# Cross-attention turned round: keys on the partitions, the maximum kept tile by tile, the sums inverted as columns, three low parts of seven by GpSimd

## The chip, the core and the metric

The kernel runs on one core of one Trainium2 chip. The metric is the device time of one execution in microseconds (us); lower is better. The work of a core is shared by five engines with queues of their own, each served in order: TensorE (PE in the profile, its weight loads PEld), VectorE (DVE), ScalarE (ACT), GpSimd (POOL) and SyncE (SP), which here only issues transfers. They wait for each other through semaphores.

## The reference

One layer of a perceiver: cross-attention, self-attention and a gated feed-forward part, each added to x. Only the first is touched. x is (8, 64, 256): 8 batches of 64 latent rows. ctx is (8, 1601, 256). There are 16 heads of 64.

```python
def _L0_xattn_ref(Q, K, V, WQ, WK, WV, WO, bO):      # Q = layernorm(x), K = V = ctx
    q = (Q @ WQ).reshape(N, ql, HEADS, DK)
    k = (K @ WK).reshape(N, kl, HEADS, DK)
    v = (V @ WV).reshape(N, kl, HEADS, DV)
    compat = jnp.einsum('nqhk,nlhk->nhql', q, k) / math.sqrt(DK)
    weights = jax.nn.softmax(compat, axis=3)
    attn = jnp.einsum('nhqk,nkhv->nqhv', weights, v).reshape(N, ql, HEADS * DV)
    return attn @ WO + bO
```

Keys and values of ctx are never made. The kernel multiplies q by WK's transpose first, so that the scores are (q WK^T) ctx^T, and it multiplies the probabilities with ctx itself and only then with WV.

## The kernel before

A *tile* is two heads of one batch: 2 x 64 = 128 query rows. There are 8 tiles a batch and 64 in all, and one *step* handles one tile. The query rows stand on the 128 partitions and the 1601 keys lie along a row.

Every large product is made from two-part operands: `x_hi` is the value rounded to the fp32r type, `x_lo` the rest, and a product is hi*hi + hi*lo + lo*hi. So every operand made on the chip is split by a copy of ScalarE (the high part) and a subtraction of VectorE (the low part).

A step on TensorE is written out in `step` (line 1060 and on), in this order:

- Four chunks of the scores of the next tile (L1024): 6 matmuls of 400 or 402 columns each into PSUM banks 0 to 3. Between them go 13 transposes of this tile's probabilities (L1009), in groups of 4, 4, 4 and 1 blocks of 128 keys, through two ring banks; ScalarE copies each group out (L447) and VectorE subtracts (L693).
- Two transposes of the tile's output before this one (L1032) and its product with WV (L1039).
- The second product, probabilities times ctx: for each of 13 blocks of keys a matmul of 512 columns (L1117, high part by both parts of ctx) and one of 256 (L1119, low part by the high part of ctx).
- The product of q by WK^T for the tile two on (L1015).

VectorE reduces the scores to a row maximum (L707, L712), ScalarE makes the exponentials with that maximum as bias and sums them in the same instruction (L457, L459), and both scale the output of 128 rows by the reciprocal of the sum (L466, L727). GpSimd only splits ctx for the second product (L352, L357): one batch in each eight steps, into a buffer of two batches. Once a batch the step also holds the 26 transposes of the next batch's ctx (L999), split by L441 and L686. SyncE loads `raw`, the ctx of the next batch, when the one before it has been transposed and split. The order on each engine is fixed by the code; nothing is scheduled at run time.

## Time and profile before

| what | value |
|---|---|
| time, median of 3 runs | 904.51 us (902.86 to 905.43) |
| the profiled execution's own time | 903.82 us |
| its span | 901.7 us |
| TensorE busy | 882.9 us, 98% of the span |
| VectorE, ScalarE, GpSimd busy | 56%, 48%, 13% |

The span is what the profiler saw of one execution, from the first instruction to the last. The 2.1 us between it and that execution's time lie around it. "Busy" is time in which an instruction was in work; a busy TensorE counts its pipelined matmuls until the last result is out, so two neighbours overlap. The chain of waits shows a matmul without that overlap: its rows there add up to the time that TensorE really took.

### The profile page before, as it was taken

How to read it: one execution, taken by the hardware profiler on the slowest of the kernel's cores; microseconds unless marked ns; L12 is line 12 of the kernel's file. 1: busy time of each engine (PE TensorE's matmuls, PEld its weight loads, DVE VectorE, ACT ScalarE, POOL GpSimd, SP SyncE). 2: the span in 40 equal slices, each digit the busy share in tenths (PEclk: the TensorE clock that was granted, in tenths of full speed). 3: DMA queues.
4: the chain of work that ended last, by engine and by line, in shares of the span. 5: the costliest groups of instructions: out<-in, count | busy, mean ns of one | idle time of the engine just before them, and what ended most of it. 6: DMA issues, size and time to landing. Idle time of an engine off the chain costs nothing.

```text
span 901.7 us, 16430 instructions
## 1 busy us (share of the span) xinstructions
PE 882.9 (98%) x6234; PEld 826.8 (92%) x6234; DVE 509.1 (56%) x1028; ACT 433.6 (48%) x975; POOL 119.2 (13%) x49
## 2 busy tenths in 40 slices
PE   6999999999999999999999999999999999999988
PEld 5899999999999999999999999999999999889988
DVE  6645555445555655555555555555446554487785
ACT  5544544445444544454445444544445444455642
POOL 6600021001300040004000400021000000325000
PEclk9999999999999999999999999999999999999999
DMA  7200020002000100001000100020000301050000
GB/s 248 74 1 1 1 73 1 1 1 74 0 0 0 73 0 0 0 11 62 0 0 0 73 0 0 0 73 0 0 0 11 129 1 44 5 175 2 2 2 24
DMA packets 14194, 26.19 MB, mean 29 GB/s; under 512 B 2760, under 2 KB 12240, under 8 KB 13136
## 3 DMA queue, kind: packets, MB, share of 16 engines
q1 hardware_dynamic: 11504, 25.18, 8.1%
q10 hardware_dynamic: 2656, 0.53, 0.3%
q8 instruction: 25, 0.41, 0.2%
q14 instruction: 9, 0.07, 0.0%
HBM read 25.18 MB, written 0.52 MB: 29 GB/s over the span
## 4 chain that ended last, share of the span: by engine, by line
PE 95%; DVE 3%; ACT 1%; issue 1%; DMA 0%; DVEq 0%
PE ps L1024 31%; PE ps L1117 21%; PE ps L1119 11%; PE ps L1009 10%; PE ps L944 8%; PE ps L1015 3%; PE ps L1039 3%; PE ps L999 2%; PE ps L1032 2%; PE ps L1138 1%; PE ps L1315 1%; ACT wp L532 0%; DVE heads L866 0%; PE ps L952 0%; DVE xn L667 0%
## 5 line engine op out<-in xcount | busy, mean ns | idle before, releaser
L1024 PE MATMUL ps<-ctxT,qp 128*128 128x400 f32 (+1 forms) x1536 | 333.9, 358 | 0.2
L1117 PE MATMUL ps<-ctxs,probsT 128*128 (+2 forms) x832 | 309.5, 409 | 0.0
L1024 PEld LDWEIGHTS ps<-ctxT,qp 128*128 128x128 f32 x1536 | 264.1, 189 | 4.9 <-DVE ctxT L686 1.9
L1119 PE MATMUL ps<-ctxs,probsT 128*128 (+2 forms) x832 | 232.0, 279 | 0.0
L693 DVE TENSOR_TENSOR probsT<-ps,probsT 128x512 fp32r<-128x512 f32 (+1 forms) x256 | 150.2, 587 | 126.2 <-ACT probsT L447 125.0
L1117 PEld LDWEIGHTS ps<-ctxs,probsT 128*128 128x128 f32 (+1 forms) x832 | 156.6, 188 | 29.2
L447 ACT ACTIVATE probsT<-ps 128x512 fp32r<-128x512 f32 (+1 forms) x256 | 131.9, 516 | 86.5 <-PE ps L1009 85.7
L1119 PEld LDWEIGHTS ps<-ctxs,probsT 128*128 128x128 f32 (+1 forms) x832 | 157.4, 189 | 0.0
L1009 PE MATMUL ps<-ident,probs 128*128 128x128 f32 (+1 forms) x832 | 132.9, 273 | 1.8 <-DVE probsT L693 1.0
L1009 PEld LDWEIGHTS ps<-ident,probs 128*128 128x128 f32 (+1 forms) x832 | 102.1, 140 | 11.5 <-issue 1.4
L457 ACT ACTIVATE probs<-ps,negmax 128x1200 f32<-128x1200 f32 x64 | 80.8, 1262 | 61.2 <-DVE negmax L714 61.2
L352 POOL CAST ctxs<-raw 128x3072 f32 (+3 forms) x16 | 25.2, 1576 | 516.5 <-PE ps L1119 501.3
L707 DVE TENSOR_REDUCE rowmax<-ps 128x1 f32<-128x1200 f32 x64 | 89.5, 1398 | 2.2 <-PE ps L1024 2.2
L719 DVE TENSOR_TENSOR rowsum<-expsum 128x1 f32<-128x1 f32 x64 | 15.3, 240 | 112.7 <-ACT probs L459 112.6
L727 DVE SCALAR_TENSOR_TENSOR o_sb<-ps,rinv,o_lo 128x256 f32<-128x256 f32 x64 | 31.0, 484 | 79.2 <-ACT o_lo L466 78.9
L466 ACT ACTIVATE o_lo<-ps,rinv 128x256 f32<-128x256 f32 x64 | 30.4, 475 | 80.2 <-PE ps L1119 79.5
L357 POOL TENSOR_TENSOR ctxs<-raw,ctxs 128x3072 f32 (+3 forms) x16 | 60.4, 3773 | 2.5 <-POOL ctxs L352 1.1
L471 ACT ACTIVATE oT<-ps 128x256 f32<-128x256 f32 x64 | 24.7, 386 | 64.4 <-PE ps L1032 64.4
L686 DVE TENSOR_TENSOR ctxT<-ps,ctxT 128x512 fp32r<-128x512 f32 (+1 forms) x64 | 35.7, 572 | 26.5 <-ACT ctxT L441 26.2
L475 ACT ACTIVATE headsT<-ps 64x64 f32 (+1 forms) x64 | 13.9, 217 | 73.3 <-PE ps L1039 73.3
L441 ACT ACTIVATE ctxT<-ps 128x512 fp32r<-128x512 f32 (+1 forms) x64 | 32.1, 506 | 31.1 <-PE ps L999 30.3
L1039 PE MATMUL ps<-oT,WVs 128*128 128x128 f32 x256 | 38.9, 274 | 0.4 <-ACT oT L471 0.4
(99 smaller groups left out, 873.7 us busy)
## 6 DMA issues: line engine op xcount, KB each, us to landing
raw<-in_ctx_dram SPq DMA_DIRECT2D x8, 1536.0 KB
WKs<-in_L_xattn_WK_dram SPq DMA_DIRECT2D x4, 256.0 KB, 4.9
WQs<-in_L_xattn_WQ_dram SPq DMA_DIRECT2D x4, 256.0 KB, 6.2
WVs<-in_L_xattn_WV_dram SPq DMA_DIRECT2D x1, 1024.0 KB, 11.7
nat<-in_L_attn_q_w_dram SPq DMA_DIRECT2D x1, 1024.0 KB, 5.7
nat<-in_L_attn_k_w_dram SPq DMA_DIRECT2D x1, 1024.0 KB, 8.3
nat<-in_L_attn_v_w_dram SPq DMA_DIRECT2D x1, 1024.0 KB, 10.6
WOs<-in_L_xattn_WO_dram SPq DMA_DIRECT2D x1, 1024.0 KB, 5.3
```

The lines of the kernel that those rows point to most:

```text
L357: pool.tensor_tensor(ctxs[0:rows, b % 2, j0:j1, 1, :], raw[0:rows, j0:j1, :], ctxs[0:rows, b % 2, j0:j1, 0, :].bitcast(F32), ALU.subtract) ...
L447: act.activation(probsT[0:rows, 0, j0:j1, :].rearrange("p j n -> p (j n)"), ps[0:rows, ring_bank(i), 0:(j1 - j0) * P], ACT.Copy).then_inc( ...
L457: act.activation(probs[:, par, 0:CL].rearrange("p (c n) -> p c n", c=NC - 1), ps[:, SC:SC + NC - 1, 0:CW], ACT.Exp, bias=negmax[:, par:par ...
L686: dve.tensor_tensor(ctxT[:, 1, :, j0 * P:j0 * P + w], src, ctxT[:, 0, :, j0 * P:j0 * P + w].bitcast(F32), ALU.subtract).then_inc(ring_free ...
L693: dve.tensor_tensor(probsT[0:rows, 1, j0:j1, :].rearrange("p j n -> p (j n)"), ps[0:rows, ring_bank(i), 0:(j1 - j0) * P], probsT[0:rows, 0 ...
L707: dve.tensor_reduce(rowmax[:, par, 0:1], ps[:, SC:SC + NC - 1, 0:CW], AX.XY, ALU.max)
L944: ins = pe.matmul(out, left(a, k), right(c, k), start=(k == 0 and a + c == 0), stop=(k == n - 1 and a == 1))
L1009: ins = pe.transpose(ps[0:r, ring_bank(i), c:c + P], probs[:, t % 2, j * P:j * P + r], ident[:])
L1024: ins = pe.matmul(ps[:, SC + n, 0:w], qp[:, a, k, :], ctxT[:, c, k, n * CW:n * CW + w], start=(r == 0), stop=(r == len(order) - 1))
L1039: ins = pe.matmul(ps[:, MISC, 0:P], WVs[:, k, t * P:(t + 1) * P], oT[:, k, :], start=(k == 0), stop=(k == KD - 1))
L1117: pe.matmul(ps[:, ACC, :], probsT[0:r, 0, j, :], ctxs[0:r, b % 2, j, :, :].rearrange("p a d -> p (a d)"), start=(j == 0), stop=False)
L1119: ins = pe.matmul(ps[:, ACC, 0:D], probsT[0:r, 1, j, :], ctxs[0:r, b % 2, j, 0, :], start=False, stop=(j == NJ - 1))
```

## The change

The score matrix is turned round. Keys stand on the partitions now, 128 of them at a time (13 tiles, the last of 65), and the rows of four head tiles lie side by side: 512 columns. This unit of work is a *group*, g from 0 to 15, two of them a batch.

- Scores: for each key tile j, 6 matmuls of 512 columns into one of three ring banks (`scores`). ScalarE copies the tile to SBUF (`keep_scores`), VectorE takes the running maximum of it straight from PSUM (`tile_max`), which frees the bank.
- The maximum over the partitions: four transposes of `runmax`, one reduction, four transposes that spread the column over a bank (`max_transposes`, `row_max`, `max_broadcast`).
- VectorE subtracts the maximum in chunks of two key tiles (`shift`, 7 chunks), ScalarE makes the exponentials (`exps`) and the high parts (`probs_hi`, three chunk buffers). The low parts of chunks 0 to 2 come from GpSimd, those of chunks 3 to 6 from VectorE (`probs_lo` on either engine).
- The sum of the probabilities is made by GpSimd, chunk by chunk (`add_sum`), and folded (`fold_sums`); TensorE sums over the partitions with a column of ones (`sum_partitions`), VectorE inverts four columns (`invert_sums`), TensorE spreads them (`broadcast_sums`).
- The second product has ctx as the weights and the probabilities as the moving operand, 6 matmuls of 512 columns a key tile (`second_product`). The probabilities and the output are no longer transposed.
- ctx is split by GpSimd in four pieces into a buffer of one batch, in every odd group, between its `add_sum`s. ctx is transposed during the second product of every even group (`turn`).

The diff, cut to the new functions and the new order (removed lines are those of the functions printed above):

```diff
--- before.py
+++ after.py
...
+    CH = [(j, min(j + 2, NJ)) for j in range(0, NJ, 2)]
+    PHC = 3
+    EARLY = 5
+    RING = 3
...
+    S = [sb("S0", [P, NJ, RW]), sb("S1", [P, NJ, RW])]
+    PL = [sb(f"PL{n}", [P, NJ, RW], F32R, at=s_at + 4 * n * NJ * RW) for n in range(2)]
+    ctxs = sb("ctxs", [P, 2, NJ, D], F32R)
+    PH = sb("PH", [P, 2 * PHC, RW], F32R)
...
@@ gpsimd @@
+def split(b, k):
+    j0, j1, rows = 4 * k, min(4 * k + 4, NJ), P if k < 3 else JR
+    if k == 0:
+        pool.wait_ge(raw_loaded, 32 * b + 32)
+    if b > 0:
+        pool.wait_ge(av_done, NCH * (2 * b - 1) + min(2 * k + 2, NCH))
+    pool.tensor_copy(ctxs[0:rows, 0, j0:j1, :], raw[0:rows, j0:j1, :]).then_inc(ctx_hi, 1)
+    pool.wait_ge(ctx_hi, 4 * b + k + 1)
+    pool.tensor_tensor(ctxs[0:rows, 1, j0:j1, :], raw[0:rows, j0:j1, :],
+                       ctxs[0:rows, 0, j0:j1, :].bitcast(F32), ALU.subtract).then_inc(ctx_ready, 1)
...
+def add_sum(g, c):
+    pool.wait_ge(exp_done, NCH * g + c + 1)
+    if c == 1:
+        if g > 0:
+            pool.wait_ge(sum_filled, g)
+        pool.tensor_tensor(psum2[:], s_chunk(g, 0), s_chunk(g, 1), ALU.add).then_inc(sum_done, 1)
     else:
+        pool.wait_ge(sum_done, NCH * g + c - 1)
+        into = psum2[0:chunk_rows(c), 0:CH[c][1] - CH[c][0], :]
+        pool.tensor_tensor(into, into, s_chunk(g, c), ALU.add).then_inc(sum_done, 1)
+def fold_sums(g):
+    pool.wait_ge(sum_done, NCH * g + NCH - 1)
+    pool.tensor_tensor(psum2[:, 0, :], psum2[:, 0, :], psum2[:, 1, :], ALU.add).then_inc(sum_done, 1)
+def probs_lo(g, c):
+    pool.wait_ge(ph_done, NCH * g + c + 1)
+    pool.wait_ge(sum_done, NCH * g + max(c, 1))
+    pool.tensor_tensor(pl_chunk(g, c), s_chunk(g, c), ph_chunk(c).bitcast(F32), ALU.subtract
+                       ).then_inc(lo_first, 1)
+block_diagonal(0)
+split(0, 0)
+block_diagonal(1)
+for k in range(1, 4):
+    split(0, k)
+pool.wait_ge(ctx_ready, 4)
+for c in range(1, EARLY):
+    add_sum(0, c)
+for g in range(NG):
+    if g % 2 == 0 and g > 0:
+        pool.wait_ge(ctx_ready, 4 * (g // 2 + 1))
+    for c in range(EARLY, NCH):
+        add_sum(g, c)
+    fold_sums(g)
+    pool.wait_ge(sum_done, NCH * (g + 1))
+    for c in range(PHC):
+        probs_lo(g, c)
+    if g < NG - 2:
+        block_diagonal(g + 2)
+    for c in range(1, EARLY):
+        if g < NG - 1:
+            add_sum(g + 1, c)
+        if g % 2 and g < NG - 1:
+            split((g + 1) // 2, c - 1)
...
@@ scalar @@
+def keep_scores(g, j):
+    n, r = s_fill(g, j), rows_of(j)
+    act.wait_ge(ring_filled, n + 1)
+    act.activation(S[g % 2][0:r, j, :], ps[0:r, ring_bank(n), :], ACT.Copy).then_inc(ring_act, 1)
+def exps(g, c):
+    act.wait_ge(sub_done, NCH * g + c + 1)
+    act.activation(s_chunk(g, c), s_chunk(g, c), ACT.Exp, scale=SCALE).then_inc(exp_done, 1)
+def probs_hi(g, c):
+    act.wait_ge(exp_done, NCH * g + c + 1)
+    if c == 0 and g > 0:
+        act.wait_ge(av_done, NCH * g)
+    if c >= PHC:
+        act.wait_ge(av_done, NCH * g + c - PHC + 1)
+    act.activation(ph_chunk(c), s_chunk(g, c), ACT.Copy).then_inc(ph_done, 1)
...
+def group(g):
+    more, far, turn = g < NG - 1, g < NG - 2, g % 2 == 0 and g < NG - 2
+    for j in range(NJ):
+        if more:
+            keep_scores(g + 1, j)
+        if j in (0, 2, 4):
+            probs_hi(g, j // 2)
+        if j in (1, 3):
+            exps(g, EARLY + j // 2)
+        if j == 4 and g > 0:
+            heads_low(g - 1)
+    if more:
+        sums_copy(g)
+    for n in range(NCH):
+        if turn:
+            ctx_split_hi(g // 2 + 1, n)
+        if n < 4:
+            probs_hi(g, 3 + n)
+        if not more and n == 3:
+            sums_copy(g)
+        if far and n in (2, 3):
+            qp_split_hi(g + 2, n - 2)
+        if more and 0 < n <= EARLY:
+            exps(g + 1, n - 1)
+for g in range(NG):
+    group(g)
...
@@ vector @@
+def tile_max(g, j):
+    n, r = s_fill(g, j), rows_of(j)
+    dve.wait_ge(ring_act, n + 1)
+    if j == 0:
+        if g > 0:
+            dve.wait_ge(mt_filled, g)
+        dve.tensor_copy(runmax[:], ps[:, ring_bank(n), :]).then_inc(ring_dve, 1)
+    else:
+        dve.wait_ge(ring_dve, n)
+        dve.tensor_tensor(runmax[0:r, :], ps[0:r, ring_bank(n), :], runmax[0:r, :], ALU.max
+                          ).then_inc(ring_dve, 1)
+def row_max(g):
+    dve.wait_ge(mt_filled, g + 1)
+    dve.tensor_reduce(mrow[:], ps[:, Y, :].rearrange("p (t n) -> p t n", n=P), AX.X, ALU.max
+                      ).then_inc(m_ready, 1)
+def shift(g, c):
+    if c == 0:
+        dve.wait_ge(mb_filled, g + 1)
+    n, r = CH[c][1] - CH[c][0], chunk_rows(c)
+    dve.wait_ge(ring_act, s_fill(g, CH[c][1] - 1) + 1)
+    dve.tensor_tensor(s_chunk(g, c), s_chunk(g, c),
+                      ps[0:r, MB, :].unsqueeze(1).broadcast_to([r, n, RW]), ALU.subtract
+                      ).then_inc(sub_done, 1)
+def probs_lo(g, c):
+    dve.wait_ge(ph_done, NCH * g + c + 1)
+    dve.wait_ge(sum_done, NCH * g + max(c, 1))
+    dve.tensor_tensor(pl_chunk(g, c), s_chunk(g, c), ph_chunk(c).bitcast(F32), ALU.subtract
+                      ).then_inc(lo_rest, 1)
...
+def normalize(g):
+    dve.wait_ge(av_done, NCH * (g + 1))
+    if g > 0:
+        dve.wait_ge(vp_filled, g)
+    for k in range(KD):
+        dve.tensor_tensor(oT[:, k, :], ps[:, ACC + k, :], rinv[:], ALU.mult).then_inc(oT_ready, 1)
...
+def group(g):
+    more, far, turn = g < NG - 1, g < NG - 2, g % 2 == 0 and g < NG - 2
+    if g > 0:
+        normalize(g - 1)
+    for j in range(NJ):
+            tile_max(g + 1, j)
+        if j in (0, 2):
+            shift(g, EARLY + j // 2)
+        if j == 5 and g > 0:
+            heads_high(g - 1)
+        if j == 10 and more:
+            invert_sums(g)
+    for n in range(NCH):
+        if turn:
+            ctx_split_lo(g // 2 + 1, n)
+        if more and n == 0:
+            row_max(g + 1)
+        if n < 4:
+            probs_lo(g, 3 + n)
+        if not more and n == 2:
+            invert_sums(g)
+        if far and n in (2, 3):
+            qp_split_lo(g + 2, n - 2)
+        if more and 0 < n <= EARLY:
+            shift(g + 1, n - 1)
+for g in range(NG):
+    group(g)
...
@@ tensor @@
+def ring_free(n):
+    if n < RING:
+        pe.wait_ge(wkT_copied, n + 1)
+    else:
+        pe.wait_ge(ring_dve, n - RING + 1)
...
+def scores(g, j):
+    n, r = s_fill(g, j), rows_of(j)
+    if j == 0:
+        pe.wait_ge(qp_ready, KD * (g + 1))
+    if g % 2 == 0 and j % 2 == 0:
+        pe.wait_ge(ring_dve, ctx_fill(g // 2, j // 2) + 1)
+    ring_free(n)
+    ins = product(ps[0:r, ring_bank(n), :], KD, lambda a, k: ctxT[:, a, k, j * P:j * P + r],
+                  lambda a, k: qp[:, a, k, :])
+    ins.then_inc(ring_filled, 1)
+def max_transposes(g):
+    pe.wait_ge(ring_dve, s_fill(g, NJ - 1) + 1)
+    if g > 1:
+        pe.wait_ge(vp_low, g - 1)
+        pe.wait_ge(vp_high, g - 1)
+    for i in range(TG):
+        ins = pe.transpose(ps[:, Y, i * P:(i + 1) * P], runmax[:, i * P:(i + 1) * P], ident[:])
+    ins.then_inc(mt_filled, 1)
+def max_broadcast(g):
+    pe.wait_ge(m_ready, g + 1)
+    if g > 0:
+        pe.wait_ge(sub_done, NCH * g)
+    for i in range(TG):
+        ins = pe.transpose(ps[:, MB, i * P:(i + 1) * P], mrow[:, i:i + 1].broadcast_to([P, P]), ident[:])
+    ins.then_inc(mb_filled, 1)
+def second_product(g, c):
+    if c < PHC:
+        pe.wait_ge(lo_first, PHC * g + c + 1)
+    else:
+        pe.wait_ge(lo_rest, (NCH - PHC) * g + c - PHC + 1)
+    pe.wait_ge(ctx_ready, 4 * (g // 2) + c // 2 + 1)
+    if c == 0 and g > 0:
+        pe.wait_ge(oT_ready, KD * g)
+    j0, j1 = CH[c]
...
+def second_product(g, c):
+    if c < PHC:
+        pe.wait_ge(lo_first, PHC * g + c + 1)
+    else:
+        pe.wait_ge(lo_rest, (NCH - PHC) * g + c - PHC + 1)
+    pe.wait_ge(ctx_ready, 4 * (g // 2) + c // 2 + 1)
+    if c == 0 and g > 0:
+        pe.wait_ge(oT_ready, KD * g)
+    j0, j1 = CH[c]
+        r = rows_of(j)
+        parts = (PH[0:r, 2 * (c % PHC) + j - j0, :], PL[g % 2][0:r, j, :])
+        for k in range(KD):
+            for a, p in ((0, 0), (1, 0), (0, 1)):
+                ins = pe.matmul(ps[:, ACC + k, :], ctxs[0:r, a, j, k * P:(k + 1) * P], parts[p],
+                                start=(j == 0 and a + p == 0), stop=(j == NJ - 1 and p == 1))
+    ins.then_inc(av_done, 1)
+def sum_partitions(g):
+    pe.wait_ge(sum_done, NCH * (g + 1))
+    if g < NG - 1:
+        pe.wait_ge(qp_ready, KD * (g + 1) + 1)
+    if g > 0:
+        pe.wait_ge(rinv_ready, g)
+    for i in range(TG):
+        ins = pe.matmul(ps[:, X, i:i + 1], psum2[:, 0, i * P:(i + 1) * P], ones[:], start=True, stop=True)
+    ins.then_inc(sum_filled, 1)
+def broadcast_sums(g):
+    pe.wait_ge(inv_ready, g + 1)
+    for i in range(TG):
+        ins = pe.transpose(ps[:, X, i * P:(i + 1) * P], isum[:, i:i + 1].broadcast_to([P, P]), ident[:])
+    ins.then_inc(inv_filled, 1)
...
+def group(g):
+    more, far, turn = g < NG - 1, g < NG - 2, g % 2 == 0 and g < NG - 2
+    if more:
+        for j in range(NJ):
+            scores(g + 1, j)
+            if j == 3 and g > 0:
+                by_wv(g - 1)
+            if j == 9:
+                sum_partitions(g)
+        broadcast_sums(g)
+    for c in range(NCH):
+        second_product(g, c)
+        if turn:
+            ctx_transposes(g // 2 + 1, c)
+        if more and c == 0:
+            max_transposes(g + 1)
+        if more and c == 1:
+            max_broadcast(g + 1)
+        if far and c in (2, 3):
+            qp_tiles(g + 2, c - 2)
+        if not more and c == 2:
+            sum_partitions(g)
+        if not more and c == 3:
+            broadcast_sums(g)
+for g in range(NG - 1):
+    group(g)
...
```

The order on GpSimd is the first place. Before, the whole of it for one batch is this (`ctxs` is the split ctx, `raw` the loaded one):

```order
L352 CAST ctxs<-raw 128x12x256
L352 CAST ctxs<-raw 65x256
L357 TENSOR_TENSOR ctxs<-raw,ctxs 128x12x256
L357 TENSOR_TENSOR ctxs<-raw,ctxs 65x256
```

After, from the first `add_sum` of an even group on (`psum_82` is the sum, `S_75` the even group's probabilities); these rows lie in the second product of the odd group and in the scores phase after it:

```order
L369 TENSOR_TENSOR psum_82<-S_75 128x1024
L358 CAST ctxs<-raw 128x1024
L360 TENSOR_TENSOR ctxs<-raw,ctxs 128x1024
L373 TENSOR_TENSOR psum_82<-psum_82,S_75 128x1024
...
L373 TENSOR_TENSOR psum_82<-psum_82,S_75 128x1024
L358 CAST ctxs<-raw 65x256
L360 TENSOR_TENSOR ctxs<-raw,ctxs 65x256
L373 TENSOR_TENSOR psum_82<-psum_82,S_75 128x1024
L373 TENSOR_TENSOR psum_82<-psum_82,S_75 65x512
L377 TENSOR_TENSOR psum_82<-psum_82 128x512
L382 TENSOR_TENSOR PL_77<-S_75,PH 128x1024 x3
```

The four splits stand between the sums now, and the fold (L377) stands behind all of them. On TensorE, a step of before reads so (scores, transposes of probabilities and output, by WV, second product):

```order
L1024 MATMUL ps<-ctxT,qp 128x400 x6
L1009 MATMUL ps<-ident,probs 128x128 x4
L1032 MATMUL ps<-ident,o_sb 128x128 x2
L1024 MATMUL ps<-ctxT,qp 128x400 x6
L1009 MATMUL ps<-ident,probs 65x128
L1024 MATMUL ps<-ctxT,qp 128x402 x6
L1039 MATMUL ps<-oT,WVs 128x128 x2
L1117 MATMUL ps<-ctxs,probsT 128x512
L1119 MATMUL ps<-ctxs,probsT 128x256
```

After, the end of the scores phase and the start of the second product of a group, with what each waits for:

```order
L1111 MATMUL ps<-ones,psum_82 128x1 [waits qp_ready,sum_done]
L1111 MATMUL ps<-ones,psum_82 128x1 x3
L971 MATMUL ps<-qp,ctxT 128x512 [waits ring_dve]
L971 MATMUL ps<-qp,ctxT 128x512 x5
...
L1118 MATMUL ps<-ident,isum 128x128 [waits inv_ready]
L1118 MATMUL ps<-ident,isum 128x128 x3
L1099 MATMUL ps<-PH,ctxs 128x512 [waits ctx_ready,lo_first]
```

The sum over the partitions (L1111) stands ahead of the last three score tiles and waits for GpSimd's fold. The third place is the taking in of the next batch's ctx. Before, VectorE subtracted its low parts (L686) in runs of two or three, between two steps' other work:

```order
L714 TENSOR_SCALAR negmax<-rowmax 128x1
L686 TENSOR_TENSOR ctxT<-ps,ctxT 128x2x256 x2
L719 TENSOR_TENSOR rowsum<-expsum 128x1
L722 RECIPROCAL rinv<-rowsum 128x1
L700 TENSOR_TENSOR qp<-ps,qp 128x256
L686 TENSOR_TENSOR ctxT<-ps,ctxT 128x2x256 x3
```

After, in an even group, ScalarE's copies of ctx (L480) alternate with the exponentials (L489), high parts (L497) and q parts (L501):

```order
L480 ACTIVATE ctxT<-ps 128x2x256
L497 ACTIVATE PH<-S_75 128x1024
L501 ACTIVATE qp<-ps 128x512
L489 ACTIVATE S_76<-S_76 128x1024
L480 ACTIVATE ctxT<-ps 128x2x256
L497 ACTIVATE PH<-S_75 65x512
L501 ACTIVATE qp<-ps 128x512
L489 ACTIVATE S_76<-S_76 128x1024
L480 ACTIVATE ctxT<-ps 128x2x256
L489 ACTIVATE S_76<-S_76 128x1024
L480 ACTIVATE ctxT<-ps 128x2x256
```

VectorE has the same pattern one hand further: each subtraction of a ctx chunk (L714) waits for the copy, and each `shift` (L740) stands behind it:

```order
L714 TENSOR_TENSOR ctxT<-ps,ctxT 128x2x256
L740 TENSOR_TENSOR S_76<-S_76,ps 128x1024
L714 TENSOR_TENSOR ctxT<-ps,ctxT 128x2x256
L740 TENSOR_TENSOR S_76<-S_76,ps 128x1024
L714 TENSOR_TENSOR ctxT<-ps,ctxT 128x2x65
L765 TENSOR_TENSOR oT<-ps,rinv 128x512 x2
L724 COPY runmax<-ps 128x512
```

Between two exponentials there now always lies a ctx copy on one engine and a subtraction on the other, and what the next scores phase needs (L765, L724) stands behind the last of them.

## Rows read from the trace of the kernel before

**Rows 1.** The page, busy time, share of the span and instructions of each engine.

```profile
PE 882.9 (98%) x6234; PEld 826.8 (92%) x6234; DVE 509.1 (56%) x1028; ACT 433.6 (48%) x975; POOL 119.2 (13%) x49
```

**Rows 2.** The chain in order of time, one step: start us, us, what.

```profile
56.09 0.44 PE ps L1009 x4
56.53 1.10 PE ps L1024 x6
...
62.10 0.44 PE ps L1039 x4
62.55 0.23 PE ps L1117
...
64.29 0.44 PE ps L1015 x4
...
67.51 0.44 PE ps L1009 x4
```

**Rows 3.** The same chain, start of the span.

```profile
12.88 4.79 PE ps L944 x24
17.68 0.87 PE ps L999 x8
...
30.01 2.80 PE ps L944 x12
```

**Rows 4.** The same chain, last block of the second product, and after.

```profile
784.25 0.12 PE ps L1119
784.37 1.31 PE ps L1138 x12
```

**Rows 5.** Groups by line and shape: busy, mean ns; idle before, releaser.

```profile
L693 DVE TENSOR_TENSOR probsT<-ps,probsT 128x512 fp32r<-128x512 f32 x192 | 132.6, 691 | 126.2 <-ACT probsT L447 125.0
L447 ACT ACTIVATE probsT<-ps 128x512 fp32r<-128x512 f32 x192 | 114.5, 597 | 67.6 <-PE ps L1009 66.7
...
L851 DVE TENSOR_TENSOR att<-ps,colmax 128x1024 f32<-128x1024 f32 x4 | 4.9, 1224 | 0.1
...
L570 ACT ACTIVATE att<-att 128x1024 f32<-128x1024 f32 x4 | 4.2, 1061 | 9.3 <-DVE att L851 9.3
...
L816 DVE TENSOR_TENSOR headsP<-headsT,headsP 128x1024 fp32r<-128x1024 f32 x1 | 1.2, 1226 | 0.4 <-ACT headsP L537 0.4
```

**Rows 6.** The same view, GpSimd's groups.

```profile
L352 POOL CAST ctxs<-raw 128x3072 f32 x6 | 16.5, 2752 | 501.3 <-PE ps L1119 501.3
...
L379 POOL TENSOR_TENSOR headsP<-headsT,headsP 128x1024 fp32r<-128x1024 f32 x3 | 7.1, 2399 | 16.8 <-ACT headsP L537 16.8
...
L357 POOL TENSOR_TENSOR ctxs<-raw,ctxs 65x256 f32 x6 | 4.4, 732 | 1.1 <-POOL ctxs L357 1.1
```

**Rows 7.** Timeline from 317 us: start, us, engine, what [idle before <-releaser].

```profile
317.90 0.59 ACT L447 ACTIVATE probsT<-ps 128x512 fp32r<-128x512 f32 x1
...
318.52 0.69 DVE L693 TENSOR_TENSOR probsT<-ps,probsT 128x512 fp32r<-128x512 f32 x1
...
321.27 6.82 POOL L357 TENSOR_TENSOR ctxs<-raw,ctxs 128x3072 f32 x1 [0.18 <-POOL ctxs L352]
```

**Rows 8.** Single lines of VectorE: duration ns min/median/max, first and last start.

```profile
L804 DVE TENSOR_TENSOR xs<-xs,lb_row x4: 414/1148/3474, 818.5 to 821.0; 128x256 f32<-128x256 f32 x4
L757 DVE TENSOR_TENSOR xs<-xs,bo_row x4: 415/415/416, 707.0 to 741.3; 128x256 f32<-128x256 f32 x4
L693 DVE TENSOR_TENSOR probsT<-ps,probsT x256: 277/692/693, 34.1 to 780.2; 128x512 fp32r<-128x512 f32 x128
```

**Rows 9.** Timeline of GpSimd from 780 us.

```profile
812.83 12.23 POOL L384 TENSOR_SCALAR fint<-fint 128x1536 f32<-128x1536 int32 x3 [14.67 <-DMA fint<-in_L_ffn_w_down_dram]
```

**Rows 10.** Busy time by stretch: us, PE busy (x), PEclk, DMA share, GB/s.

```profile
861.00:862.00 1.00, 0.00 (x0) 1.00 0.00 0
...
864.00:865.00 1.00, 1.00 (x5) 0.50 0.00 0
...
868.00:869.00 1.00, 1.00 (x11) 1.00 0.00 0
```

**Rows 11.** Timeline of TensorE from 862 us.

```profile
862.07 1.16 PE L1253 MATMUL ps<-att,v 64*64 64x64 f32 x64 [1.61 <-DVE att L860]
863.84 4.50 PE L944 MATMUL ps<-wp,heads 128*128 128x256 f32 x24 [0.61 <-DVE heads L866]
868.18 0.60 PE L952 MATMUL ps<-ident,xn 128*128 128x128 f32 x4
868.54 3.12 PE L944 MATMUL ps<-wp,heads 128*128 128x256 f32 x24
```

**Rows 12.** Timeline from 27 us, the second load of ctx.

```profile
27.11 0.34 SPq L280 DMA_DIRECT2D raw<-in_ctx_dram  x1
...
33.71 2.75 POOL L352 CAST ctxs<-raw 128x3072 fp32r<-128x3072 f32 x1 [6.68 <-DMA raw<-in_ctx_dram]
```

726 lines of the change are left out of this document (258 added, 468 removed).

## The prediction

> **What bounds the kernel now.** The page first: TensorE is busy 98% of the span, VectorE 56%, ScalarE 48%, GpSimd 13% [rows 1]. The chain of waits in order of time then shows what a step is made of. One step, from its first transposes to the next step's, takes 67.51 - 56.09 = 11.42 us, nearly all of it TensorE [rows 2]. A chunk of scores is 1.10, four transposes 0.44 (0.11 each), two full-precision products with WV or WK 0.44, and five blocks of the second product take 64.29 - 62.55, 0.35 each. 4 x 1.10 + 13 x 0.11 + 0.22 + 0.44 + 0.44 + 13 x 0.35 = 11.5: a step is its TensorE work without gaps. The 26 transposes of a batch's ctx add 2.8 (eight in 0.87 [rows 3]). So four steps are one new group, and a *pair* of groups, one batch, costs 8 x 11.42 + 2.8 = 94.2 now. The second product ends at 784.4 [rows 4], 117.3 before the end.
>
> **TensorE's work after.** Twelve matmuls of 512 columns took 2.80, 0.233 each [rows 3]. A group has 78 of them for scores and 78 for the second product: 36.4. The 12 small transposes cost 1.3; the eight products with WK and eight with WV 3.5. For the four one-column products no row exists: between nothing and the 0.9 that four full products cost; I take 0.9. Sum 42.1, against 45.7 for four steps. A pair is 87.1 with ctx: 7.1 less. That is what TensorE could give back if it never waited, 57 us over eight pairs.
>
> **The other engines' load.** 512 columns cost VectorE 0.69 and ScalarE 0.60, 1024 cost 1.22 and 1.06 [rows 5]. VectorE has 13 maxima, 7 shifts, 4 low parts and the splits of qp and ctx: about 27.6 a group; ScalarE 25.8. GpSimd needs 2.40 for 1024 columns of two inputs, 0.73 for 256, hence 1.3 for 512; 2.75 for a cast of 3072, hence 1.0 for 1024 [rows 6]. Its dependent instructions stand 0.18 apart; ScalarE's result reaches VectorE 0.03 later [rows 7]. Five sums of 1024, one of 512, the fold, three low parts: 21.8 a group, and 11.3 for ctx every second one. No engine is full. What counts is when each result comes, so I followed the queues, with these durations.
>
> **Wait one, GpSimd, once a pair.** Zero is the start of an odd group's second product. ScalarE and VectorE follow each other: high part 3 from 3.0 (chunk 0 must be used first) to 4.1, low part to 5.3, the next pair of them to 8.4, shift 0 to 9.7, exponential 0 to 10.8, high 5 to 11.8, low 5 to 13.1, q part to 13.8, shift 1 to 15.0, exponential 1 to 16.1; with the hand-overs 16.5. Only now may GpSimd make its first sum, and behind it stand, up to the fold: five sums (12.0), three splits of ctx (10.2) and a small one (1.1), a sum and a fold of 512 (2.6), seven gaps (1.3): 27.2. It ends at 44.4, with 0.7 for a collision (below). TensorE reaches the sum over the partitions, ahead of score tile 10, at 20.8 (second product, transposes, WK) + 14.0 (ten tiles) + 1.8 (WV) = 36.6. It waits 7.8. Behind it in TensorE's queue stand three score tiles and the whole second product; nothing covers it, for the odd group has no ctx transposes and the two other engines had caught up. Before, GpSimd had a batch's time for one split.
>
> **Wait two, the ctx hand-overs, once a pair.** In an even group's second product each exponential waits for a shift, which stands behind a ctx subtraction, which waits for ScalarE's ctx copy, which stands behind the exponential before. Exponential 0 ends at 12.4. Then one round with high part, low part and q part (5.9), one with the short ones (5.0), two bare ones (0.60 + 0.69 + 1.22 + 1.06 = 3.6 each) and the last copy and subtraction (0.6): 31.1, and with a collision (1.2) and some twenty hand-overs (0.6) 32.9. TensorE is through at 23.6, and by the three ring banks its score tile 2 needs the last of it, 26.4 when undisturbed. Behind it VectorE normalizes (1.4) before the first maximum, which frees the ring for tile 3. Followed on to tile 7, where TensorE leads again, the delay is 7.0. The bank count is the cover here; GpSimd's fold of the odd group comes at some 43, TensorE at 46, so there is no third wait.
>
> **The shared port.** VectorE's add of lb_row took up to 3474 ns, the like of it with bo_row always 415; GpSimd was at work (L384) in the first case, and the reads of two SBUF operands are what sets them apart from L693, which reads one from PSUM and never exceeded 693 ns, though GpSimd split ctx beside it [rows 8, 9]. So only the four low parts that VectorE keeps can collide; by the times above one does in each phase (chunk 6 with the first sum): 1.2 on VectorE, 0.7 on GpSimd. The sum contains them. The Trainium skill (SBUF — State Buffer, "SBUF: two separate sides") has the pair of ports as an exclusive lock that a VectorE instruction with two SBUF inputs and a GpSimd instruction that reads SBUF hold for their whole length, with the loser blocked. By that rule the price is that of the rows; the trace agrees.
>
> **TensorE's clock.** The granted clock fell to 0.50 (1.2 GHz) at 864, behind a stretch in which TensorE idled a full microsecond and more [rows 10, 11]: 24 matmuls took 4.50, the same 3.12 a little later. After a wait of 7.8 I expect this too: 1.7 lost, and 0.7 of the second wait's scattered gaps.
>
> **The pair:** 87.1 + 7.8 + 1.7 + 7.0 + 0.7 = 104.3, against 94.2.
>
> **Both ends.** Start: TensorE's projections begin at 12.9 [rows 3]. The memset of qbd is shorter, which may bring the layer norm forward, between 0 and 2.7; I take 1.5. Projections 11.8, ctx 2.8, qp 1.8 and its split 1.5: the first scores at 29.3, for 18.2. Maxima, qp of group 1, its split: 5.6, to 53.1. The next scores phase starts with five shifts and exponentials queued ahead of its first copy and loses 4.8: 18.2 + 4.8 + 1.3 puts the first second product at 77.4. Seven pairs: 807.5. Group 14 has no ctx, but the last group's sums hang on its exponentials: 22.2 for exponential 2, then five sums (12), two short ones, the first low part: 37.2 until TensorE may go on, 18 more than its work. Group 15: 18.2 + 1.3 + 1.7 of clock. Its end is 865.9. Behind it 117.3 less 1.8, since three weight transposes and more are done in the wait: 981.4. Instructions without a wait between them run closer than their durations say; over the ends and seven pairs I take 3.5 off: 978. The profiled execution was 903.82, 2.1 over its span, so 980; it lay 0.7 under the median. The load of ctx costs nothing: 6.6 us from issue to use [rows 12], and over 20 lie between GpSimd's last split and the next transposes. If it had no cover it would add those 6.6 a pair.
>
> **Rivals.** *Only GpSimd is late* (20%). The ctx hand-overs fit, because ScalarE and VectorE overlap more than end to start. For: rows with no wait between neighbours. Against: every hand-over in the chain is a true dependence. Time: 980 - 7 x 7.7 = 926. *The exponentials come early* (11%), the faster case. Both waits hang on them: if each came some 5 us sooner in either phase, GpSimd would start sooner and the ring be free. It decides at the point where a pair waits 6.3 instead of 17.2 (76 / 7 = 10.9 less). With no wait in the pairs: 980 - 7 x 17.2 = 860. Against: the high part of chunk 3 waits for the use of chunk 0, so nothing can start before 3.0, and the rest is durations from rows. *More collisions* (12%). Each low part of VectorE that meets a sum waits up to 2.4, as the 3474 ns did, and holds GpSimd for 1.2; if two more meet in each phase, some 5 us a pair: 1015. For: GpSimd works about 60% of a pair, not 13%. Against: in the first half of each second product it has nothing to do. *No change* (2%) is the faster case by half.
>
> **Numbers.** My forecast has 55%, 955 to 1005 by itself. A difference of 0.3% is about what a measurement can tell. The range takes in the GpSimd-only case down to 915 and the collisions up to 1015; the faster case, the even one, and what lies above stay out.
>
> **What would show it.** Right: TensorE's longest wait at the sum over the partitions, some 8 us, seven or eight times, released by GpSimd's fold; the next at a score matmul of odd groups, released by VectorE's ctx subtraction; a granted clock below 1.0 in many slices; VectorE's low parts with a maximum well over 1.23 us; about 42 us of TensorE work a group. Wrong: if the fold came before tile 9 was done, wait one is gone; if the scores after an even group start without gaps, wait two. The prediction as a whole falls if exponential 1 of an odd group's second product ends well before 16 us in.

## The result, and the profile after

The changed kernel takes **970.48 us** (median of 4 runs, 969.21 to 970.53), the kernel before 904.41 (902.86 to 905.43) beside it: a ratio of 1.0729, 95% interval 1.071 to 1.0747. It is 7.3% slower. The forecast was 980, the range 915 to 1015. One execution of all in this document stands apart: 1655.59 for e11, beside five between 855.13 and 857.20, with a granted clock of 1.00; its cause is open, and the interval of e11 leaves it out.

The page of the kernel after: busy time, and the granted clock in 40 slices. The line of before is [rows 1].

```profile
PE 860.5 (89%) x4890; PEld 716.6 (74%) x4890; DVE 550.9 (57%) x748; ACT 454.7 (47%) x695; POOL 478.5 (49%) x272
...
PEclk9999999789979998999798989999899978999999
```

TensorE is busy 22 us less than before, in a span that is 67 us longer. It waits now, 11% of the time, and in 10 slices of 40 its clock is below 0.9 of full speed. GpSimd went from 13% to 49% and yet has half its time free: its share of the span does not show that it sets the pace anywhere.

The waits of TensorE after, us in total, times, longest:

```profile
PE ps L1111 <- POOL psum L377: 39.8, 7, 5.7
PE ps L971 <- DVE ctxT L714: 25.8, 19, 1.7
PE ps L992 <- DMA WKs<-in_L_xattn_WK_dram: 7.2, 1, 7.2
PE ps L1099 <- POOL PL L382: 6.4, 1, 6.4
PE ps L971 <- DVE runmax L724: 5.9, 8, 3.4
```

The first two rows are the two waits of the prediction: the sum over the partitions behind GpSimd's fold, seven times with at most 5.7 us, and score tiles behind VectorE's low part of ctx, 19 times. The rest are mostly waits of the two ends, and the longest single waits, 7.2 and 6.4, are among these; the fold leads by its total.

One pair of groups in TensorE's timeline: start, us, engine, what [idle before <- releaser]. The second product of the odd group starts at 332.99. L1037 is the last transpose of ctx in the even group, L1133 the product with WV, L1118 the transposes that spread the inverted sums, behind the last score tile.

```profile
306.52 0.28 PE L1037 MATMUL ps<-ident,raw 65*128 65x65 f32 x2
308.14 1.61 PE L971 MATMUL ps<-qp,ctxT 128*128 128x512 f32 x6 [1.33 <-DVE ctxT L714]
311.48 1.66 PE L971 MATMUL ps<-qp,ctxT 128*128 128x512 f32 x6 [1.73 <-DVE ctxT L714]
314.29 3.35 PE L971 MATMUL ps<-qp,ctxT 128*128 128x512 f32 x12 [1.15 <-DVE ctxT L714]
317.48 1.95 PE L1133 MATMUL ps<-oT,WVs 128*128 128x128 f32 x16
...
327.58 0.95 PE L1111 MATMUL ps<-ones,psum 128*128 128x1 f32 x8
328.39 4.40 PE L971 MATMUL ps<-qp,ctxT 128*128 128x512 f32 x18
...
332.63 0.60 PE L1118 MATMUL ps<-ident,isum 128*128 128x128 f32 x4
...
375.74 1.86 PE L1111 MATMUL ps<-ones,psum 128*128 128x1 f32 x8 [5.67 <-POOL psum L377]
377.47 6.01 PE L971 MATMUL ps<-qp,ctxT 128*128 128x512 f32 x18
...
383.31 0.60 PE L1118 MATMUL ps<-ident,isum 128*128 128x128 f32 x4
...
513.24 6.48 PE L971 MATMUL ps<-qp,ctxT 128*128 128x512 f32 x18 [1.07 <-DVE ctxT L714]
```

Both sums over the partitions of the pair are here. The first starts at once: eight matmuls of one column in 0.95, then 18 score matmuls in 4.40. The second waits 5.67, takes 1.86, and the same 18 matmuls behind it take 6.01: 2.5 us lost to the lower clock beside the wait itself. (The granted clock was 1.00 up to 374, fell to 0.50 still inside the wait, and was 1.00 again from 381.) This is the mildest case: behind the seven waits of this kind they take 6.01 to 7.24. The last row is a later pair, in which the clock fell at the ctx waits too (in two of seven pairs), 18 matmuls in 6.48. The second product of the next group starts at 383.67.

What GpSimd does meanwhile:

```profile
349.01 2.41 POOL L369 TENSOR_TENSOR psum<-S 128x1024 f32<-128x1024 f32 x1 [17.37 <-issue]
351.35 1.52 POOL L358 CAST ctxs<-raw 128x1024 fp32r<-128x1024 f32 x1
352.94 2.42 POOL L360 TENSOR_TENSOR ctxs<-raw,ctxs 128x1024 fp32r<-128x1024 f32 x1
...
374.43 1.26 POOL L377 TENSOR_TENSOR psum<-psum 128x512 f32<-128x512 f32 x1
```

And exponential 1, on ScalarE:

```profile
347.81 1.06 ACT L489 ACTIVATE S<-S 128x1024 f32<-128x1024 f32 x1 [2.54 <-DVE S L740]
```

GpSimd stands still for 17.37 us ahead of its first sum, because that is first in its queue and exponential 1 is not there, and from then on it works without a gap until the fold ends at 375.69. (The profile names no releaser for those 17 us, only "issue"; exponential 1 ends at 348.87, 0.14 before it starts.) Splits of ctx lie in that stretch, a cast and a subtraction each, whose ctx was in place before: the first two could have been made in the 17 us. Run e1 below makes them there. That is the lost time of the odd groups.

And VectorE beside the second product of an even group:

```profile
301.41 0.69 DVE L714 TENSOR_TENSOR ctxT<-ps,ctxT 128x512 fp32r<-128x512 f32 x1 [1.61 <-ACT ctxT L480]
302.01 1.95 DVE L747 TENSOR_TENSOR PL<-S,PH 65x512 fp32r<-65x512 f32 x1
...
307.30 0.69 DVE L714 TENSOR_TENSOR ctxT<-ps,ctxT 128x512 fp32r<-128x512 f32 x1 [1.61 <-ACT ctxT L480]
307.91 1.21 DVE L740 TENSOR_TENSOR S<-S,ps 128x1024 f32<-128x1024 f32 x1
310.73 0.69 DVE L714 TENSOR_TENSOR ctxT<-ps,ctxT 128x512 fp32r<-128x512 f32 x1 [1.61 <-ACT ctxT L480]
```

From the ctx subtraction at 307.30 to the next it is 3.43, and in each round VectorE waits 1.61 for ScalarE's ctx copy, which stands there behind an exponential, which waits for VectorE's shift. The low part of 65x512 at 302.01 takes 1.95, against 0.69 where GpSimd does nothing (at 839.04): the collision of chunk 6.

### The profile page after: what moved, and what is told of

Read it like the earlier page. It is cut to its first block, busy times and chain, and to the rows that moved or that the text cites. A ratio compares the mean times of both kernels' runs of the same rounds, so it can differ in the third digit from the quotient of the medians.

```text
span 968.7 us, 12451 instructions
## 1 busy us (share of the span) xinstructions
PE 860.5 (89%) x4890; PEld 716.6 (74%) x4890; DVE 550.9 (57%) x748; ACT 454.7 (47%) x695; POOL 478.5 (49%) x272
## 4 chain that ended last, share of the span: by engine, by line
PE 39%; POOL 20%; issue 18%; DVE 15%; ACT 6%; DMA 1%; POOLq 0%; SPq 0%; DVEq 0%; ACTq 0%
PE ps L971 25%; POOL psum L373 9%; PE ps L1099 6%; POOL ctxs L360 6%; DVE S L740 5%; POOL ctxs L358 3%; DVE PL L747 3%; PE ps L1111 2%; ACT PH L497 2%; ACT ctxT L480 2%; ACT S L489 2%; POOL psum L369 2%; PE ps L1133 2%; DVE ctxT L714 1%; POOL psum L377 1%
## 5 line engine op out<-in xcount | busy, mean ns | idle before, releaser
L971 PE MATMUL ps<-qp,ctxT 128*128 128x512 f32 (+1 forms) x1248 | 328.5, 419 | 36.0 <-DVE ctxT L714 25.8
L971 PEld LDWEIGHTS ps<-qp,ctxT 128*128 128x128 f32 (+1 forms) x1248 | 240.6, 197 | 107.9 <-DVE ctxT L714 23.2
L1099 PE MATMUL ps<-PH,ctxs 128*128 128x512 f32 (+1 forms) x832 | 267.1, 402 | 7.2 <-POOL PL L382 6.4
L727 DVE TENSOR_TENSOR runmax<-ps,runmax 128x512 f32<-128x512 f32 x192 | 132.7, 691 | 188.9 <-ACT S L485 188.0
L485 ACT ACTIVATE S<-ps 128x512 f32<-128x512 f32 (+1 forms) x208 | 123.5, 594 | 171.2 <-PE ps L971 171.2
L373 POOL TENSOR_TENSOR psum<-psum,S 128x1024 f32<-128x1024 f32 (+1 forms) x80 | 173.1, 2164 | 60.4 <-ACT S L489 56.5
L489 ACT ACTIVATE S<-S 128x1024 f32<-128x1024 f32 (+1 forms) x112 | 111.9, 999 | 171.5 <-DVE S L740 170.1
L1099 PEld LDWEIGHTS ps<-PH,ctxs 128*128 128x128 f32 (+1 forms) x832 | 150.4, 190 | 35.7 <-POOL PL L382 6.8
L1099 PE MATMUL ps<-PL,ctxs 128*128 128x512 f32 (+1 forms) x416 | 163.8, 394 | 0.0
L497 ACT ACTIVATE PH<-S 128x1024 fp32r<-128x1024 f32 (+1 forms) x112 | 110.9, 991 | 53.2 <-PE ps L1099 53.2
L740 DVE TENSOR_TENSOR S<-S,ps 128x1024 f32<-128x1024 f32 (+1 forms) x112 | 125.3, 1133 | 0.0
L382 POOL TENSOR_TENSOR PL<-S,PH 128x1024 fp32r<-128x1024 f32 x48 | 113.1, 2386 | 1.3
L714 DVE TENSOR_TENSOR ctxT<-ps,ctxT 128x512 fp32r<-128x512 f32 (+1 forms) x56 | 35.4, 635 | 85.5 <-ACT ctxT L480 85.5
L1111 PE MATMUL ps<-ones,psum 128*128 128x1 f32 x128 | 21.6, 290 | 39.8 <-POOL psum L377 39.8
L1111 PEld LDWEIGHTS ps<-ones,psum 128*128 128x128 f32 x128 | 21.9, 251 | 43.6 <-POOL psum L377 42.8
L480 ACT ACTIVATE ctxT<-ps 128x512 fp32r<-128x512 f32 (+1 forms) x56 | 30.0, 540 | 32.6 <-PE ps L1037 32.6
L1133 PE MATMUL ps<-oT,WVs 128*128 128x128 f32 x256 | 34.7, 294 | 5.0 <-DVE oT L765 5.0
L1133 PEld LDWEIGHTS ps<-oT,WVs 128*128 128x128 f32 x256 | 34.0, 208 | 6.8 <-DVE oT L765 5.6
```

The source lines that it names most:

```text
L373: pool.tensor_tensor(into, into, s_chunk(g, c), ALU.add).then_inc(sum_done, 1)
L382: pool.tensor_tensor(pl_chunk(g, c), s_chunk(g, c), ph_chunk(c).bitcast(F32), ALU.subtract).then_inc(lo_first, 1)
L485: act.activation(S[g % 2][0:r, j, :], ps[0:r, ring_bank(n), :], ACT.Copy).then_inc(ring_act, 1)
L489: act.activation(s_chunk(g, c), s_chunk(g, c), ACT.Exp, scale=SCALE).then_inc(exp_done, 1)
L497: act.activation(ph_chunk(c), s_chunk(g, c), ACT.Copy).then_inc(ph_done, 1)
L727: dve.tensor_tensor(runmax[0:r, :], ps[0:r, ring_bank(n), :], runmax[0:r, :], ALU.max).then_inc(ring_dve, 1)
```

## The experiments

All start from the changed kernel and leave nothing out of the computation. The kernel before had a median of 903.1 to 903.7 beside them and of 904.41 beside the changed kernel, so a gain against the 970.48 may be up to 1.3 us too large. The granted clock is that of the profiled execution. "A pair" is a seventh of a total. An edit shifts the line numbers: L975 of e1, L986 of e3 and L971 of the changed kernel are the same line.

| kernel | median us | ratio to before, 95% interval | granted clock |
|---|---|---|---|
| changed kernel | 970.48 | 1.071 to 1.0747 | 0.947 |
| e1, splits of ctx early | 914.08 | 1.0086 to 1.0131 | 0.972 |
| e2, ctx copies ahead | 928.82 | 1.0266 to 1.03 | 0.963 |
| e3, both | 881.78 | 0.9734 to 0.9768 | 0.973 |
| e4, low parts on VectorE | 986.94 | 1.0902 to 1.0939 | 0.941 |
| e5, e3 and a later sum | 863.63 | 0.953 to 0.9564 | 0.984 |
| e6, e5 and bias earlier | 861.71 | 0.9512 to 0.9544 | 0.984 |
| e7, e6 and last group | 862.31 | 0.9507 to 0.9557 | 0.982 |
| e8, later sum only | 946.46 | 1.0457 to 1.0492 | 0.955 |
| e9, e7 and last group again | 860.57 | 0.9513 to 0.9548 | 0.990 |
| e10, e9 and another start | 867.30 | 0.9584 to 0.961 | 0.982 |
| e11, e9 and bias at the start | 856.73 | 0.947 to 0.9494 | 0.992 |

**e1: is the late fold only the order of GpSimd's queue?**

```diff
+                splits = g % 2 and g < NG - 1
+                if splits:
+                    split((g + 1) // 2, 0)
+                    split((g + 1) // 2, 1)
                 for c in range(1, EARLY):
                     if g < NG - 1:
                         add_sum(g + 1, c)
-                    if g % 2 and g < NG - 1:
-                        split((g + 1) // 2, c - 1)
+                    if splits and c in (2, 4):
+                        split((g + 1) // 2, c // 2 + 1)
```

> The changed kernel, with two of the four splits of ctx moved on GpSimd: in an odd group the first two stand ahead of the four early sums (GpSimd is idle there in the changed kernel's trace), the third behind sum 2, the fourth behind sum 4. Nothing else is moved. Theory A (GpSimd's chain up to the fold sets when TensorE may sum over the partitions, once a pair): 6.9 us leave the chain, the fold comes at 37 to 38 us after the start of the odd group's second product instead of 42.7, TensorE's wait of 5.7 us falls under 1.5, and with it go the 2.6 us lost at the lower clock behind it: 6 to 8 us a pair, 920 to 930 us against 970.5. Rival B (the wait only stands where another would: the ring or the ctx copies): less than 2 us a pair, above 957. Rival C (the splits now meet VectorE's low parts of chunks 4 and 5 and the gain goes back): VectorE's low parts (L747) average well over 1516 ns, and the time stays above 945.

Measured: 914.08, 56.4 less, 8.1 a pair: theory A, and a little more than its 6 to 8. It is still 1.1% slower than the kernel before. The waits of TensorE in e1:

```profile
PE ps L975 <- DVE ctxT L718: 24.8, 19, 1.7
...
PE ps L1115 <- POOL psum L377: 7.0, 7, 1.2
```

The wait for the fold went from 39.8 to 7.0, the ctx waits stayed (25.8, now 24.8). 32.8 us of waiting removed gave 56.4; most of what is over is clock (0.947 became 0.972). So the wait is GpSimd's order, not its load. What is left of it is 0.95 to 1.25 us a pair, and behind that the 18 score matmuls take 4.40 in three pairs and 5.97 or 5.98 in three; in the seventh 16 of them are in the trace, in 3.94, which is full clock too.

**e2: is the second wait the order of ScalarE's queue?** In even groups each ctx copy goes one exponential earlier:

```diff
                 if turn:
                     for n in range(NCH):
                         if n < 4:
                             ctx_split_hi(g // 2 + 1, n)
                             probs_hi(g, 3 + n)
                         ...
+                        if n == 1:
+                            exps(g + 1, 0)
+                        if n >= 3:
+                            exps(g + 1, n - 2)
+                            if n < NCH - 1:
+                                ctx_split_hi(g // 2 + 1, n + 1)
```

> The changed kernel, with the order of ScalarE alone changed in the second product of an even group: from the third chunk on each copy of ctx stands one exponential earlier, so that no exponential lies between the last shift and the next ctx subtraction. Theory A (a serial hand-over between ScalarE and VectorE makes the start of the odd group's scores late): the three gaps ahead of the first three score tiles (1.33, 1.73, 1.15 us in the changed kernel's trace) shrink to under 1 us together; 4 to 5 us a pair, 935 to 943 us. Rival B (VectorE's amount of work there, not the order, is the limit): the last ctx subtraction still ends some 31 us after the start of the second product and the time stays within 5 us of 970.5. Rival C (the gain becomes a longer wait for GpSimd's fold in the same group): the fold of odd groups would then hold TensorE, which it does not in the changed kernel; the time stays above 955.

Measured: 928.82, 41.7 less, 6.0 a pair, more than the 4 to 5 of theory A. No ctx wait is left among TensorE's waits: 25.8 of idle gone gave 41.7, since the delay was longer than the idle and the clock fell less (0.947 became 0.963). The wait for the fold is as it was:

```profile
PE ps L1122 <- POOL psum L377: 39.7, 7, 5.7
```

**e3: both.**

> Both orders changed, the splits on GpSimd and the ctx copies on ScalarE. Theory A (two separate waits, one in either group of a pair, which add): the gains add, 880 to 893 us, faster than the kernel before (904.4), by 1.2% to 2.7%. Rival B (one wait hides part of the other): more than 10 us above the sum of the two single gains. If the clock at the lower level was a consequence of the waits, the mean granted clock rises from 0.947 to over 0.98.

Measured: 881.78, 88.7 less, and 2.5% faster than the kernel before. The two gains by themselves add up to 98.1, so 9.4 are missing, just under the 10 of rival B, and the clock of 0.973 is lower than the 0.98 that I expected. TensorE's timeline in e3, an even boundary and an odd one:

```profile
251.02 1.05 PE L1126 MATMUL ps<-ones,psum 128*128 128x1 f32 x8 [0.95 <-POOL psum L377]
251.93 5.97 PE L986 MATMUL ps<-qp,ctxT 128*128 128x512 f32 x18
...
297.22 0.95 PE L1126 MATMUL ps<-ones,psum 128*128 128x1 f32 x8
298.03 4.40 PE L986 MATMUL ps<-qp,ctxT 128*128 128x512 f32 x18
```

The wait for the fold is 0.95 here and costs more than it lasts: the 18 matmuls behind it take 5.97 instead of 4.40. Without a wait, in the other group, they take 4.40. This fall comes in six pairs of seven here, in three in e1: of the missing 9.4 us, some 3 x 1.6 are this; the rest is open.

**e4: more meetings on the shared port.** The three low parts of GpSimd go to VectorE, between the maxima 1, 3 and 5:

```diff
@@ gpsimd @@
-                for c in range(PHC):
-                    probs_lo(g, c)
@@ vector @@
+                    if j in (1, 3, 5):
+                        probs_lo(g, j // 2)
```

> One part of the change undone: the first three low parts of a group, GpSimd's in the changed kernel, are VectorE's, in the scores phase behind the maxima of tiles 1, 3 and 5. GpSimd's fold doesn't stand behind them, so theory A says that the wait for the fold isn't shortened: in itself the move is worth only the earlier low part ahead of the last group's second product, 2 to 5 us less. Against it stand three more meetings of VectorE's low parts with GpSimd's sums in each group: if each side waits for the other's whole instruction, the fold of even groups comes up to 3.7 us later, which TensorE pays in full: 970 to 995 us, L747 on average over 1.8 us. Rival D (collisions cost little, and GpSimd's 7.2 us of low parts were what made it late): 925 to 955.

Measured: 986.94, 16.5 more. The low parts of VectorE and the sums of GpSimd by shape (busy, mean ns; idle before), in e4 and then in the changed kernel:

```profile
L373 POOL TENSOR_TENSOR psum<-psum,S 128x1024 f32<-128x1024 f32 x64 | 172.4, 2694 | 58.1 <-ACT S L486 56.6
L744 DVE TENSOR_TENSOR PL<-S,PH 128x1024 fp32r<-128x1024 f32 x96 | 158.0, 1647 | 36.5 <-ACT PH L494 36.3
```

```profile
L373 POOL TENSOR_TENSOR psum<-psum,S 128x1024 f32<-128x1024 f32 x64 | 152.7, 2386 | 58.1 <-ACT S L489 56.5
...
L747 DVE TENSOR_TENSOR PL<-S,PH 128x1024 fp32r<-128x1024 f32 x48 | 62.4, 1301 | 51.6 <-ACT PH L497 51.4
```

The same sum of GpSimd became 0.31 us longer, the same low part of VectorE 0.35. Both engines pay for a meeting. The mean of 1.65 stayed under the 1.8 of the expectation. TensorE's waits for the running maximum (L724 and L721) went from 5.9 to 26.4 us, those for the fold hardly changed (39.8, now 38.0). What the 16.5 is made of isn't separated: three more low parts stand ahead of maxima in VectorE's queue, and they would do so without a meeting too. That GpSimd has three low parts less to make did not shorten the wait for the fold, as theory A had it, and rival D, 925 to 955, is refuted.

**e5: what brings the clock down?** The sum over the partitions goes two score tiles back, behind tile 11, and VectorE's reciprocal one maximum back:

```diff
@@ tensor @@
-                        if j == 9:
+                        if j == 11:
                             sum_partitions(g)
@@ vector @@
-                    if j == 10 and more:
+                    if j == 11 and more:
                         invert_sums(g)
```

> As e3_both, with the sum over the partitions two score tiles later on TensorE (behind tile 11 instead of 9) and VectorE's reciprocal one maximum later. In e3_both the sum still waited 1.0 to 1.2 us for GpSimd's fold seven times, and the 18 matmuls behind it took 5.94 to 5.97 us instead of 4.40. Theory A (this short wait is what brings the clock down): both go, 7 x (1.2 + 1.6) = 20 less than e3_both, 862 us, granted clock above 0.985. Rival B (the clock falls for another reason, the eight one-column matmuls for instance, wherever they stand): the wait goes, the half clock stays, 7 x 1.2 = 8 less, 873. Rival C: what is saved comes back as a wait of TensorE for the copy or the reciprocal of the sums, or for the running maximum: 875 to 882.

Measured: 863.63, 18.2 less than e3, as theory A had it (862): 6.9 of waiting and six slow stretches of 1.6 (the expectation speaks of seven; the seventh took 4.40) are 16.5 of it. One pair in e5:

```profile
274.70 0.28 PE L1052 MATMUL ps<-ident,raw 65*128 65x65 f32 x2
280.42 1.95 PE L1148 MATMUL ps<-oT,WVs 128*128 128x128 f32 x16
...
293.30 0.95 PE L1126 MATMUL ps<-ones,psum 128*128 128x1 f32 x8
294.11 1.58 PE L986 MATMUL ps<-qp,ctxT 128*65 128x512 f32 x6
...
334.90 0.95 PE L1126 MATMUL ps<-ones,psum 128*128 128x1 f32 x8
335.71 1.58 PE L986 MATMUL ps<-qp,ctxT 128*65 128x512 f32 x6
```

No wait and no slow matmul; from the first scores of one even group (274.79) to those of the next (360.87) it is 86.1 us. That is the TensorE work of a pair, measured without waits. The one-column matmuls by themselves don't bring the clock down; together with the idle microsecond ahead of them they had. The granted clock, 0.984, stayed a little under the 0.985 of the expectation.

**e8: the later sum in the changed kernel, alone.** The same edit as in e5.

> The changed kernel with the sum over the partitions two score tiles later and nothing else. The wait of 5.7 us per pair should shrink by the two tiles it is moved past, 2.9 us, to 2.8; the ctx hand-overs stay. Theory A (only the place of TensorE's wait against GpSimd's fold counts): 7 x 2.9 = 20 less, 950 us; the clock falls behind the shorter wait all the same, for two tiles fewer. Rival B: the fold is bound to TensorE's own progress and moves with it: 970.

Measured: 946.46, 24.0 less (3.4 a pair), theory A with 20. TensorE in e8:

```profile
366.72 1.56 PE L1111 MATMUL ps<-ones,psum 128*128 128x1 f32 x8 [2.97 <-POOL psum L377]
368.14 2.80 PE L971 MATMUL ps<-qp,ctxT 128*65 128x512 f32 x6
```

The wait shrank by 5.67 - 2.97 = 2.7, the two tiles it was moved past, and the matmuls behind it are slow (2.80 instead of 1.58). In sum the waits for the fold went from 39.8 to 20.8. The fold does not follow TensorE; only its place against TensorE's counts.

**e6, e7, e9: the tail and the last group.** In e6 VectorE's four additions of bo_row go ahead of three weight subtractions; in e7 the last group's low parts 0, 1 and 2 of GpSimd go ahead of its sums 4, 5 and 6, one each; in e9 all three ahead of them, with ScalarE's high parts of weights and heads moved ahead of the copy of the inverted sums. In e7 and e9 sum 4 moves too, and the last group's sum over the partitions stands behind chunk 4 of the second product instead of chunk 2, with its reciprocal and copy later to match.

```diff
@@ vector, e6 @@
-            wts(0, 1, 2)
             dve.wait_ge(rows_loaded, 16 * 4)
             for i in range(NI):
                 add_bias(0, bo_row, i)
+            wts(0, 1, 2)
@@ gpsimd, last group, e7 @@
+                if g == NG - 1:
+                    probs_lo(g, 0)
+                    add_sum(g, 4)
+                    probs_lo(g, 1)
+                    add_sum(g, 5)
+                    probs_lo(g, 2)
+                    add_sum(g, 6)
+                    fold_sums(g)
@@ gpsimd, last group, e9 @@
+                if g == NG - 1:
+                    for c in range(PHC):
+                        probs_lo(g, c)
+                    for c in range(4, NCH):
+                        add_sum(g, c)
+                    fold_sums(g)
```

> As e5_both_later_sum, with VectorE's four additions of bo_row to x moved ahead of the first three low parts of the output weights, to a time at which GpSimd is idle. In e3_both they took 8.02 us for four (0.41 each undisturbed), beside GpSimd's low parts of the heads, and the normalization of the last group's output stood behind them: TensorE waited 2.05 for it. Theory A (a collision on SBUF put in front of the last product with WV is part of the tail's surplus): 2 to 4 less than e5_both_later_sum. Rival B: the tail is bound elsewhere and nothing changes, within 1 us.

Measured: 861.71 beside 863.63, whose runs overlap (860.45 to 862.96, and 861.82 to 864.51): not to be told apart, and neither theory is settled by it. The additions did get short. The same four in the changed kernel, and then in e6:

```profile
842.58 8.02 DVE L825 TENSOR_TENSOR xs<-xs,bo_row 128x256 f32<-128x256 f32 x4
850.52 1.28 DVE L765 TENSOR_TENSOR oT<-ps,rinv 128x512 f32<-128x512 f32 x2
```

```profile
735.64 1.42 DVE L840 TENSOR_TENSOR xs<-xs,bo_row 128x256 f32<-128x256 f32 x4
```

> As e6_tail_bias_first, with the last group's three low parts of GpSimd put between its sums (low part 0 ahead of sum 4, low part 1 ahead of sum 5, low part 2 ahead of sum 6), and the sum over the partitions of the last group behind chunk 4 of the second product instead of chunk 2. TensorE waited 6.7 us for low part 0 there. Theory A (the wait is only GpSimd's order): 5 to 7 less than e6_tail_bias_first, and the half clock behind it is gone too, 1 to 2 more. Rival B: the exponentials of the last group are as late as the sums, GpSimd's first low part comes at most 2 earlier: 0 to 2 less.

Measured: 862.31 beside 861.71, nothing gained of the 5 to 7 expected. TensorE's waits in e7:

```profile
PE ps L995 <- POOL headsP L432: 3.7, 1, 3.7
...
PE ps L1123 <- POOL PL L382: 3.3, 2, 2.6
```

The wait for low part 0 (6.7 in e3, 7.7 in e6's trace) was traded for 3.3 for low parts behind it and for 3.7 for the heads. That wait went by the order alone, as theory A says, and I had left out who stood next in the queues.

> As e7_last_group, with GpSimd's three low parts of the last group all ahead of its sums 4, 5 and 6 and the fold, and ScalarE's high parts of the output weights and of the heads between its last high parts of the probabilities instead of behind the copy of the inverted sums. In e7_last_group the wait for low part 0 was gone, but TensorE waited 3.3 us for low parts 1 and 2, which stood behind sums, and 3.75 for GpSimd's low part of the heads, whose high part stood on ScalarE behind that copy. Theory A (both are queue order and nothing else): 5 to 8 us less than e7_last_group, 855 us. Rival B (the end is bound by something these waits only covered, the chain of layer norms or a transfer): within 2 us of e7_last_group.

Measured: 860.57 (858.09 to 863.16), 1.7 less than e7 with overlapping runs, not the 5 to 8 of theory A. VectorE in e9:

```profile
725.48 11.03 DVE L848 TENSOR_TENSOR xs<-xs,bo_row 128x256 f32<-128x256 f32 x4
736.43 1.87 DVE L844 TENSOR_TENSOR wp<-ps,wp 128x512 fp32r<-128x512 f32 x3
```

GpSimd worked from 704 to 739 without a gap there, and the four additions, put ahead of the weights in e6, met it: 11.03 for four, and TensorE waited 6.8 for the weights behind them.

**e11: the same additions where GpSimd has nothing to do.**

```diff
             for j in range(NJ):
                 tile_max(0, j)
+                if j == 4:
+                    dve.wait_ge(rows_loaded, 16 * 4)
+                if 4 <= j < 4 + NI:
+                    add_bias(0, bo_row, j - 4)
```

> As e9_last_group_2, with VectorE's four additions of bo_row between the first group's maxima at some 37 us, where GpSimd has nothing to do. In e9_last_group_2 they took 11.03 us for four, beside GpSimd's split of the output weights and of the heads, the low parts of the weights stood behind them, and TensorE waited 6.8 us for these. Theory A (the whole wait is this collision, an addition costs 0.41 alone): 5 to 7 less, 854 us. Rival B (VectorE's low parts of the weights meet the same GpSimd instructions, or GpSimd's heads are the next to be late): 0 to 3 less.

Measured: 856.73 (median of six with the one that stands apart; the other five have 856.40), 3.8 less than e9. Two rows of VectorE in e11:

```profile
39.74 0.41 DVE L779 TENSOR_TENSOR xs<-xs,bo_row 128x256 f32<-128x256 f32 x1
40.52 0.69 DVE L750 TENSOR_TENSOR runmax<-ps,runmax 128x512 f32<-128x512 f32 x1 [0.36 <-ACT S L496]
```

0.41 each, inside a wait that is there anyway. The gain lies between the theories (5 to 7, and 0 to 3): TensorE now waits 1.55 in the place of the 6.8.

**e10: the first group's shifts spread out.** This edits e9:

```diff
-            for c in range(EARLY):
+            for c in range(2):
                 shift(0, c)
             ...
+                    if g == 0 and j in (1, 3, 5, 7, 9):
+                        shift(g, (j + 3) // 2)
```

> As e9_last_group_2, with the first group's shifts and exponentials 2 to 6 spread between the maxima and copies of group 1's score tiles, instead of five of them ahead of the first copy. TensorE waited 3.4 us in this place for the running maximum, with three ring banks full. Theory A: 2 to 3.4 us less than e9_last_group_2. Rival B (the first group's sums come too late then, as in the odd groups of the changed kernel): no gain, the wait moves to the sum over the partitions.

Measured: 867.30, 6.7 more than e9. Where the wait went is rival B's account; that it would be a loss, neither had. The wait in e9, and the one in e10, of TensorE:

```profile
61.83 14.25 PE L994 MATMUL ps<-qp,ctxT 128*128 128x512 f32 x54 [3.34 <-DVE runmax L747]
```

```profile
80.04 1.58 PE L1138 MATMUL ps<-ones,psum 128*128 128x1 f32 x8 [4.04 <-POOL psum L377]
81.48 2.80 PE L998 MATMUL ps<-qp,ctxT 128*65 128x512 f32 x6
```

With the exponentials spread out GpSimd's sums are spread out too, its fold ends 7.3 us later (79.98, 72.66 in e9), and TensorE waits 4.04 for it and runs slowly behind. It is the odd group's wait once more, made by hand.

## Why the prediction was right

**Direction and cause.** Both waits that I had followed are there, in the places named, and each goes away by an edit of one queue's order: 56.4 us for one (e1), 41.7 for the other (e2). Together they give back 88.7, more than the 66 us that the change lost, and e3 is faster than the kernel before.

**TensorE's work of a pair**, 87.1: measured 86.1 in e5. The work of eight pairs fell as worked out; it was the one gain, and it was there. The 94.2 of a pair before is worked out from its chain of waits.

**Wait one**, from zero at 332.99: exponential 1 expected at 16.5, GpSimd's first sum starts at 16.0; fold expected at 44.4, ends at 42.7; TensorE expected at 36.6, there at 37.1; wait expected 7.8, measured 5.67. The difference is 1.7 from the chain, whose instructions follow each other closer than their durations add up, and 0.5 from TensorE.

**Wait two**: expected 7.0, as the delay of TensorE. Its idle time there is 25.8 in all, 3.7 a pair, and in the pair shown 1.33, 1.73 and 1.15, 4.21. The delay is longer than the idle: from the last transpose of ctx to the product with WV it is 317.48 - 306.52 = 10.96, and 280.42 - 274.70 = 5.72 without the waits in e5, so 5.2, at a granted clock of 1.00; about 1.0 lies around the three waits and not in them. The mechanism is that of the text and the size was 1.8 too large, as was the chain: the last ctx subtraction ends 30.9 after the second product's start, where I had 32.9. Back-to-back instructions on ScalarE stand 0.97 apart where the row says 1.06, since a duration includes an end that the next one overlaps.

**The clock**: expected 1.7 and 0.7, together 2.4 a pair. From the sum over the partitions to the transposes that spread the inverted sums it is 332.63 - 327.58 = 5.05 without a wait, and 7.57 (383.31 - 375.74) to 8.80 behind the seven waits for the fold: 3.3 more on the mean, where I had 1.7. The ctx waits brought the clock down in two pairs only and cost 2.1 more there, 0.6 a pair. Together 3.9. I had taken the price of one slow stretch [rows 11]; here it went on through most of the 18 matmuls, and by the second product the clock was full again in all seven pairs. This is the term of a pair that I had too small.

**The pair**: expected 104.3, measured (788.79 - 79.96) / 7 = 101.3. Wait one was 2.1 less; wait two 2.3 less, with the shorter delays of the two pairs at the lower clock (some 4.7 on the mean without the clock); the work 1.0 less; the clock 1.5 more; short waits for the maximum, 0.4, and some 0.5 that I can't place, were not in the sum. Over seven pairs that is 21 too much.

**The ends.** First scores at 31.1 (29.3): the shorter memset gained nothing, since TensorE began the projections at 12.86, as before [rows 3]; I had taken 1.5. First second product at 79.96 (77.4). The last group's second product comes 35.7 after that of group 14 (37.2), with 6.44 for GpSimd's low part 0; it ends at 846.4, 21.9 long (21.2). **The tail** is the term that was mis-sized on the other side: 122.3 instead of 115.5. VectorE's four additions of bo_row, 415 ns each before [rows 8], took 8.02 together beside GpSimd's low parts of the heads, and the last normalization stood behind them: TensorE waited 2.06 and ran the 16 matmuls behind it in 3.68 instead of 1.95. I had the collision and its price in [rows 8], and looked for it only in the groups. 2.06 and 1.73 are 3.8 of the 6.8; where the other 3.0 went I have not settled. The runs that move the additions speak for their weight without measuring this one: e6 gained 1.9, hardly above its scatter, e11 3.8 against e9.

**The sum.** -21 for the pairs, +2.6 and -1.5 and +0.7 at the ends, +6.8 in the tail, and +3.5 which I had taken off for overlap and which is in the measured pairs already: -9, the difference between the span of 978 that I had added up and the measured one of 968.7. (That execution took 970.51, 1.8 over its span where I had added 2.1.) Terms of both signs; that the total is closer than its parts is luck.

**The rivals.** *Only GpSimd is late* is refuted: e1, which leaves the ctx hand-overs as they are, still waits 24.8 us for them, and e2 gains 41.7 by their order alone. *The exponentials come early* was true in kind and not in size: the first of an odd group came as worked out (10.9, expected 10.8), exponential 1 0.6 earlier and the last of an even group 2 earlier, not 5. *More collisions*: in the groups one per phase, as summed; the low part of 65x512 took 2160 ns on the mean, three times its 0.69, those of 128x1024 only 1301. The Trainium skill (SBUF — State Buffer, "SBUF: two separate sides") has the loser of the shared port blocked for the other's whole instruction; the trace agrees: 2.6 for an addition of 0.41 beside an instruction of GpSimd of 2.5 (three of these in 7.58).

## What to carry to other kernels

An engine that is half idle can still set the time, when the first instruction in its queue waits for something late and work that was ready long ago stands behind it. Look for a long wait followed by a stretch without gaps, and ask of each instruction in that stretch whether it could have been made in the wait. And when a wait is removed, write down who is the next in each queue before believing the gain: e7 and e10 lost theirs to exactly that.

## What the runs showed of the hardware that I had not expected

Short waits of TensorE can cost more than they last, and not every time. A wait of 0.95 to 1.25 us, with eight one-column matmuls behind it, was followed by the lower of the two clock levels (1.2 GHz, 18 matmuls in 5.97 instead of 4.40) in six pairs of seven in e3 and in three of seven in e1, with the same TensorE instructions around it; of the two longest, 1.23 was followed by it and 1.25 was not. The ctx waits of up to 1.7 brought it down in two pairs of seven in the changed kernel. Without a wait the one-column matmuls did nothing (e5). What decides from pair to pair is open. In sum the lower clock cost the changed kernel some 3.9 us a pair against 9.4 of the idle time of the two waits.

A collision on VectorE is not a little: four additions of 256 columns took 1.42 alone and 8.02 or 11.03 beside GpSimd's work on SBUF, and by e4 GpSimd's sums pay too, 2694 ns instead of 2386.
